# One gather per 512-edge group, kept in DRAM and reloaded for every node tile that visits it

### What does this kernel compute?

```python
# A, twice: graph attention (slope 0.2, self loops); once more with edge attributes and moments (slope 0.01)
e = leaky_relu(alpha_s[src] + alpha_d[dst])
w = exp(e - segment_max(e, dst)[dst])
out = segment_sum(w * h[src], dst) / segment_sum(w, dst)
# B, twice: gated convolution, then relu and batch norm
agg = segment_sum(sigmoid(k[dst] + q[src]) * v[src], dst)
# C: edge MLP with a maximum
e = relu(concat(x[dst], x[src] - x[dst]) @ W1.T + b1) @ W2.T + b2
agg = segment_max(e, dst)
```

### What does the change do?

GpSimd gathers each of the 196 groups once per pass, in order, into a ring of four slots apart from G (in the C pass, into the unused half of G's rows; in A and B the ring lies on the space of SO and HT, which only C uses). It waits only for the store of the slot's former group. SyncE stores each group to DRAM when its gathers have landed, waits for that store, and counts it in `landed`. ScalarE issues, ahead of its own stages, a load into G for every one of the 220 visits, from the group that the visit names, once the slot is free and the group is stored; it also takes over the loads of ROWB and of the resets. The visit list gets a second half with the group number. The source indices come straight from the input, turned on TensorE, in place of the records of the visits.

```diff
-KEPT = NG // 2
+NGP = -(-SPANS // U) * U
+assert NGP * Q <= -(-NG * Q // P) * P
...
-        kept_d = nc.dram_tensor("kept_d", [KEPT, P, Q * WT], f32)
+        tv_d = nc.dram_tensor("tv_d", [2 * VB, P], i32)
+
...
-        SO = sb("SO", [D, 2, Q * P])
+        SH = sb("SH", [P, 4 * Q * P])
+        SO = SH[0:D, 0:2 * Q * P].rearrange("p (a i) -> p a i", a=2)
+        RING = SH[:, :].rearrange("p (a q w) -> p a q w", a=U, q=Q)
...
-        HT = sb("HT", [D, 2, Q * P])
+        HT = SH[0:D, 2 * Q * P:4 * Q * P].rearrange("p (a i) -> p a i", a=2)
...
-        def direct(n, g):
-            return KINDS[n] != "A" or g.c % 2 == 0
-
         def rows_in(n, g):
 
-            if not direct(n, g):
-                return f"kept_in{g.slot}", ring(n, g, 16)
-            return f"rows_in{g.slot}", ring(n - 3 * (g.c % 2), g, 64)
-
-        FILLS = [-(-(KEPT - s) // U) for s in range(U)]
-
-        def ahead(n, g, per, a=0):
-            return g.rounds(per, n * FILLS[g.slot] * per + per + a * per)
-
-        def kept_all(e, n):
-            for s in range(U):
-                e.wait_ge(sem(f"kept_out{s}"), 16 * (n + 1) * FILLS[s])
+            return f"rows_in{g.slot}", ring(n, g, 16)
 
 
         def pool_pass(e, n):
             w = TW[n]
+            if n == 0:
+                e.wait_ge(sem("indices_made"), 2)
             e.wait_ge(sem("table_written"), 16 * TABLE_PARTS * (n + 1))
 
-            def fetch(v, slot, done):
+            for p in range(NGP):
+                if n + p >= U:
+                    e.wait_ge(sem(f"stored{p % U}"), 16 * (n * (NGP // U) + p // U))
                 for q in range(Q):
+                    c = p * Q + q
                     e.indirect_dma_start(
-                        out=G[:, slot, q, 0:w], out_offset=None, in_=tabs[n][:, :],
-                        in_offset=bass.IndirectOffsetOnAxis(ap=SRCI[:, v * Q + q:v * Q + q + 1], axis=0),
-                    ).then_inc(sem(done), 16)
-
-            if KINDS[n] == "A":
-                for a in range(KEPT):
-                    if a >= U:
-                        e.wait_ge(sem(f"kept_out{a % U}"), ahead(n, At(a), 16, a=-1))
-                    fetch(2 * a + 1, a % U, f"ahead_in{a % U}")
-                kept_all(e, n)
-            for v in range(NG):
-                if direct(n, At(v)):
-                    free, val = rows_free(n, At(v), -U)
-                    if val > 0:
-                        e.wait_ge(sem(free), val)
-                    fetch(v, v % U, f"rows_in{v % U}")
-
-        def act_ahead(e, n):
-
-            def keep(g):
-                gate(e, "act", sem(f"ahead_in{g.slot}"), ahead(n, g, 64))
-                e.dma_start(kept_d[bass.ds(g.times(1), 1), :, :].rearrange("o p (q w) -> p (o q) w", q=Q),
-                            G[:, g.slot, :, 0:WT]).then_inc(sem(f"kept_out{g.slot}"), 16)
-
-
-            steps(e, [(0, keep)], KEPT, after_head=(lambda: act_moments(e)) if n == 2 else None)
-            for s in range(U):
-                e.wait_ge(sem(f"ahead_in{s}"), 64 * (n + 1) * FILLS[s])
-
-        def sp_kept(e, n):
-
-            kept_all(e, n)
+                        out=fresh(n, p)[:, q, :], out_offset=None, in_=tabs[n][:, :],
+                        in_offset=bass.IndirectOffsetOnAxis(ap=SRCI[:, c:c + 1], axis=0),
+                    ).then_inc(sem(f"gathered{p % U}"), 16)
+
+        def fresh(n, p):
+            if KINDS[n] == "C":
+                return G[:, p % U, :, D:2 * D]
+            return RING[:, p % U, :, 0:TW[n]]
+
+        def sp_store(e, n):
+            w = TW[n]
+            for p in range(NGP):
+                k = n * (NGP // U) + p // U + 1
+                e.wait_ge(sem(f"gathered{p % U}"), 64 * k)
+                e.dma_start(held[w][p:p + 1, :, :].rearrange("o p (q w) -> p (o q) w", q=Q), fresh(n, p))\
+                    .then_inc(sem(f"stored{p % U}"), 16)
+                e.wait_ge(sem(f"stored{p % U}"), 16 * k)
+                e.sem_inc(sem("landed"), 1)
+
+        def act_load(e, n):
+            w = TW[n]
 
             def load(g):
-                if not direct(n, g):
-                    gate(e, "sp", sem("picked"), grp(n, g, a=-U))
-                    e.dma_start(G[:, g.slot, :, 0:WT],
-                                kept_d[bass.ds(half(g), 1), :, :].rearrange("o p (q w) -> p (o q) w", q=Q))\
-                        .then_inc(sem(f"kept_in{g.slot}"), 16)
-
-            steps(e, [(0, load)])
-
-
-        def sp_stream(e, n):
+                p = span_of(e, g)
+                free, val = rows_free(n, g, -U)
+                gate(e, "act", sem(free), val)
+                hold(e, sem("landed"), p + (n * NGP + 1))
+                e.dma_start(G[:, g.slot, :, 0:w],
+                            held[w][bass.ds(p, 1), :, :].rearrange("o p (q w) -> p (o q) w", q=Q))\
+                    .then_inc(sem(f"rows_in{g.slot}"), 16)
+            return load
+
+
+        def act_rows(e, n):
             w = 2 if KINDS[n] == "A" else 1
 
             def load(g):
-                gate(e, "sp", sem("ohT_ready"), grp(n, g, a=-U))
+                gate(e, "act", sem("ohT_ready"), grp(n, g, a=-U))
                 at = bass.ds(g.times(Q * P), Q * P)
                 e.dma_start(ROWB[:, g.slot, 0:w * Q * P].rearrange("p (r i) -> p r i", r=w),
                             rows_d[0:w, at].unsqueeze(0).to_broadcast([P, w, Q * P])).then_inc(sem(f"row_in{g.slot}"), 16)
+            return load
+
+        def act_resets(e):
 
             def load_resets(g):
-                gate(e, "sp", sem("scanned"), grp(0, g, a=-U))
+                gate(e, "act", sem("scanned"), grp(0, g, a=-U))
                 at = bass.ds(g.times(Q * P), Q * P)
                 e.dma_start(RSTB[:, g.slot, :].unsqueeze(1),
                             rows_d[2:3, at].unsqueeze(0).to_broadcast([D, 1, Q * P])).then_inc(sem(f"reset_in{g.slot}"), 16)
-
-            steps(e, [(0, load), (4, load_resets)] if KINDS[n] == "C" else [(0, load)])
+            return load_resets
 
...
-        def half(g):
-            return g.c // 2 if g.i is None else g.i * (U // 2) + g.c // 2
-
         def tile_of(e, g):
-            return e.value_load(TVR[0:1, bass.ds(g.times(Q), 1)], min_val=0, max_val=TILES - 1)
+            return e.value_load(TVR[0:1, bass.ds(g.times(1), 1)], min_val=0, max_val=TILES - 1)
+
+        def span_of(e, g):
+            return e.value_load(TVR[0:1, bass.ds(g.times(1, VP // Q), 1)], min_val=0, max_val=SPANS - 1)
...
-                steps(e, [(1, join), (1, fields)])
+                steps(e, [(0, act_load(e, n)), (1, join), (1, fields)])
...
-                steps(e, [(3, gates)])
+                steps(e, [(0, act_rows(e, n)), (1, act_load(e, n)), (3, gates)])
...
-                steps(e, [(4, hidden), (5, hT), (8, fields), (8, ends)])
+                steps(e, [(0, act_rows(e, n)), (1, act_load(e, n)), (4, act_resets(e)), (4, hidden), (5, hT), (8, fields), (8, ends)])
...
+            src, R0, R1 = A["src"], (VB - 1) * P * P, FULL * P
+            e.dma_start(SRC_P[:, 0:VB - 1, :], src[0:R0].rearrange("(k p i) -> p k i", p=P, i=P)).then_inc(sem("src_in"), 16)
...
+            e.wait_ge(sem("src_turned"), 1)
+            for h, (k0, k1) in enumerate(HALVES):
+                e.tensor_copy(SRCI[:, k0 * P:k1 * P], B[6 + h][:, 0:(k1 - k0) * P]).then_inc(sem("indices_made"), 1)
...
-                sp_stream(e, n)
-                if KINDS[n] == "A":
-                    sp_kept(e, n)
+                sp_store(e, n)
...
+                if n == 0:
+                    e.wait_ge(sem("rows_stored"), 48)
                 if KINDS[n] == "A":
-                    act_ahead(e, n)
+                    steps(e, [(0, act_rows(e, n))], after_head=(lambda: act_moments(e)) if n == 2 else None)
```

More of the change, by code:

```diff
@@ L42 @@
 REC = 6 * P
-NF = 11
-F_SRC, F_DREL, F_EREL, F_A0, F_A1, F_M, F_XW, F_SHI, F_W, F_SLO, F_S = range(NF)
+NF = 10
+F_DREL, F_EREL, F_A0, F_A1, F_M, F_SHI, F_XW, F_W, F_SLO, F_S = range(NF)
+V_SRC = F_S
 WT = D + 1
@@ L147, in build @@
         rows_d = nc.dram_tensor("rows_d", [3, VP * P], bf16)
-        tv_d = nc.dram_tensor("tv_d", [VB, P], i32)
-        kept_d = nc.dram_tensor("kept_d", [KEPT, P, Q * WT], f32)
+        tv_d = nc.dram_tensor("tv_d", [2 * VB, P], i32)
+        held = {w: nc.dram_tensor(f"held{w}_d", [NGP, P, Q * w], f32) for w in sorted(set(TW))}
         tabs = [nc.dram_tensor(f"tab{k}_d", [TILES * P, w], f32) for k, w in enumerate(TW)]
@@ L187, in build @@
         FLD = sb("FLD", [P, NF, VP])
-        TVR = sb("TVR", [1, VP], i32)
+        TVR = sb("TVR", [1, 2 * VP // Q], i32)
+        SRCI = sb("SRCI", [P, VP], u32)
         AS = sb("AS", [P, TILES])
@@ L221, in build @@
         TVP = tmp("TVP", [P, VB])
-        TVPI = tmp("TVPI", [P, VB], i32)
+        TVPI = tmp("TVPI", [P, 2, VB], i32)
+        SPF = tmp("SPF", [P, VB])
         CVF = tmp("CVF", [P, VB])
@@ L227, in build @@
         REC_S = flat(FLD)[:, 0:VB * REC].bitcast(i32).rearrange("p (v r) -> p v r", r=REC)
-        VF = tmp("VF", [P, NF - 1, VB, P])
```

(39 more changed lines are left out.)

### What did one profiled run look like?

The page is one execution under the profiler, slowest core; times in us unless marked ns, Lnnn a source line. Parts: engine busy times, 40 slices in busy tenths (PEclk is TensorE's granted clock), DMA queues, the critical chain, the costliest instruction groups (busy, mean ns, idle before and its releaser), DMA issues.

```text
span 7300.3 us, 168662 instructions
## 1 busy us (share of the span) xinstructions
PE 4494.4 (62%) x39928; PEld 3644.0 (50%) x39929; DVE 4148.0 (57%) x13344; ACT 797.1 (11%) x2725; POOL 5179.5 (71%) x5298
## 2 busy tenths in 40 slices
PE   3551677555177745437755555555555555999998
PEld 2441566444166635336655555544555553555554
DVE  7992555799155566435564444444444445777777
ACT  0000111000011100011110000000000001222222
POOL 2777677677677767767757777766777775777775
PEclk7555555555555555555555555555555555555555
DMA  4884222588322258822223232222222222222222
GB/s 102 169 168 83 46 53 53 118 169 169 46 53 53 50 117 189 156 47 53 53 54 78 78 78 78 78 69 73 78 78 78 78 78 52 64 65 65 65 65 51
DMA packets 848777, 610.66 MB, mean 84 GB/s; under 512 B 487176, under 2 KB 763504, under 8 KB 848687
## 3 DMA queue, kind: packets, MB, share of 16 engines
q1 hardware_dynamic: 498350, 328.23, 19.7%
q0 software_dynamic: 169520, 235.13, 16.2%
q10 hardware_dynamic: 180817, 46.36, 2.9%
HBM read 557.22 MB, written 54.42 MB: 84 GB/s over the span
## 4 chain that ended last, share of the span: by engine, by line
POOL 33%; issue 12%; DMA 5%; DVE 3%; DVEq 1%; PE 1%; ACT 0%; POOLq 0%; ACTq 0%
POOL G L309 33%; DMA G<-tab_d,FLD 5%; DVE OEF L696 1%; DVEq L386 1%; DVE MSG L728 0%; PE bank L1049 0%; PE bank L1116 0%; PE bank L1038 0%; PE bank L587 0%; DVEq L696 0%; DVE PR L720 0%; DMA tab_d<-TB 0%; DVE ACC L689 0%; DVE OT L378 0%; DVEq L689 0%
## 5 line engine op out<-in xcount | busy, mean ns | idle before, releaser
L309 POOL DMA_INDIRECT G<-tab_d,FLD x5280 | 5171.3, 979 | 2036.4 <-issue 1601.0
L587 PE MATMUL bank<-G,OEF 128*128 128x68 f32 x5280 | 1205.0, 423 | 466.2 <-DMA G<-tab_d,FLD 446.0
L587 PEld LDWEIGHTS bank<-G,OEF 128*128 128x128 f32 x5280 | 1150.5, 330 | 521.3 <-issue 521.0
L587 PE MATMUL bank<-MSG,OEF 128*128 128x64 f32 x3520 | 854.0, 424 | 665.5 <-DVE MSG L728 660.8
L587 PEld LDWEIGHTS bank<-MSG,OEF 128*128 128x128 f32 x3520 | 783.7, 328 | 723.4 <-issue 703.1
L696 DVE TENSOR_SCALAR OEF<-iotab,GF 128x128 f32<-128x128 bf16 (+1 forms) x3520 | 930.0, 340 | 190.4 <-issue 106.1
L720 DVE TENSOR_TENSOR PR<-bank,G 128x256 f32<-128x256 f32 x660 | 280.4, 425 | 1158.4 <-DMA G<-tab_d,FLD 1148.5
L401 PE MATMUL bank<-ATB,OT 128*128 128x25 bf16 x7920 | 522.4, 182 | 642.4 <-DVE OT L378 523.2
L571 PE MATMUL bank<-KS,OT 128*128 x7920 | 621.1, 240 | 346.0 <-DVE PR L720 289.5
L689 DVE TENSOR_TENSOR ACC<-ACC,bank 128x68 f32 (+1 forms) x1320 | 287.5, 218 | 899.5 <-PE bank L587 632.6
L401 PEld LDWEIGHTS bank<-ATB,OT 128*128 128x128 bf16 x7920 | 427.2, 105 | 691.5 <-issue 640.4
(11 more groups left out here) (287 smaller groups left out, 3443.8 us busy)
## 6 DMA issues: line engine op xcount, KB each, us to landing
ROWB<-rows_d SPq DMA_DIRECT2D x660, 256.0 KB
G<-tab_d,FLD POOLq DMA_INDIRECT x5280
ROWB<-rows_d SPq DMA_DIRECT2D x660, 128.0 KB
kept_d<-G ACTq DMA_DIRECT2D x330, 130.0 KB
G<-kept_d SPq DMA_DIRECT2D x330, 130.0 KB
OHC<-rows_d SPq DMA_DIRECT2D x220, 64.0 KB
tab_d<-TB SPq DMA_DIRECT2D x4, 512.0 KB, 3.2
tab_d<-TB SPq DMA_DIRECT2D x6, 227.5 KB, 4.3
```

What stands on the lines that cost most here:

```text
L309: e.indirect_dma_start(out=G[:, slot, q, 0:w], out_offset=None, in_=tabs[n][:, :], in_offset=bass.IndirectOffsetOnAxis(ap=SRCI[:, v * Q + ...
L587: mm = e.matmul(B[5 + g.par(2)][:, 0:w], OEF[:, g.par(2), q * P:(q + 1) * P], src(g, q), start=(q == 0), stop=(q == Q - 1))
```

### What were the times without the change?

| | |
|---|---|
| time, median of 3 | 7310.6 us (7309.26 to 7311.7) |
| profiled execution | 7303.58 us, span 7300.3 us |
| GpSimd busy | 5179.5 us, 71%; 5280 gathers of 5171.3 us, 979 ns each |
| TensorE busy | 4494.4 us, 62% |
| VectorE busy | 4148.0 us, 57% |
| ScalarE busy | 797.1 us, 11% |
| chain that ended last | POOL 33%, issue 12%, DMA 5% |
| DMA | 610.66 MB, mean 84 GB/s |
| granted TensorE clock | 0.5 in all but the first of 40 slices (0.7) |

### What was expected?

GpSimd's gathers were taken to bound the kernel. Savings of 242 us (B), 441 (A) and 35 (C), less 42 for the way through DRAM and 100 for serial stores, make 576: from 7310.6 to about 6735 us, range 6610 to 6960.

### Faster or slower?

Change in run time: -6.6%.

The changed kernel takes 6834.0 us (median of 4, 6830.12 to 6837.09) against 7311.15 us (median of 4) on the same chip: a ratio of 0.9343, 95% interval 0.933 to 0.9356, or 477 us less. The profiled executions have spans of 7300.3 us before and 6835.3 us after, 465 us less; what follows divides up these 465 us.

A forecast was written before the change was run, and what follows sets the result against it.

The forecast's parts named there:

- the cost of storing one group at a time: Score stretches of the three A passes: GpSimd waits for SyncE's one-by-one stores, charged 100 us in all.
- B passes: Two B passes: 96 fewer gathers at 1.26 us each save 121 us a pass, 242 us together.
- C pass: C pass: TensorE is busy 185 of 190 us, so only some 35 us can go before it bounds.
- A passes, the gathers: Three A passes: 121 us for fewer gathers plus 26 us for the pause around the segment maxima, 441 us together.
- The pause: Around the segment maxima in an A pass: 126 gathers where 147 fit, so 26 us saved per pass.
- the way through DRAM at a pass's end: After each pass's last gather: a store and a load add an estimated 7 us per pass, 42 us in all.
- The accumulation was said to keep up: Accumulation half of an A pass: TensorE needs 1.8 us a group, with about 500 us left after the scores.
- The way to a slower kernel: Every pass: serial stores over 6 us each bound 196 groups, time near 7400 us; slower given chance 0.06.

### Why was the prediction right?

The direction and its cause were right, and the time, 6834 us, lies within the range of 6610 to 6960 us, 99 us above the forecast 6735. The main cause of the outcome is the number of gathers: 784 a pass for 880, on an engine whose gathers bound every A and B pass before the change. With the 96 taken up again in each pass and all else left as changed, the kernel took 7416.8 us against 7337.7 us for the kernel before on that chip, so the gain was gone. The size of one term, the cost of storing one group at a time, was off by more than half. Point by point:

- **B passes.** The forecast was 96 gathers at 1.26 us, 121 us a pass, less 7 us for a last store and load: 228 us for two. Measured 109.4 + 112.7 = 222 us: GpSimd's gathers took 119 and 121 us less, and its idle time at the end of a pass grew by 9 us each time. The rate of the gathers did hold, 119 in 150 us, though the traffic more than doubled, and one store at a time was fast enough there.
- **C pass.** The forecast was 35 us before TensorE bounds it, less 7: 28. Measured 21.8. In the middle of the pass TensorE is busy 150.00 of 150 us, and the chain that ended last runs through nothing else there:

```profile
by line: PE bank L603 39.1%; PE bank L597 17.6%; PE bank L617 15.6%; PE bank L562 15.1%; PE bank L609 12.5%
```

- **A passes, the gathers.** The forecast was 121 us for the gathers and 26 for the pause around the segment maxima, less 7: 420 us for three, before the cost of the stores. In a kernel that lets up to three stores be in flight, and is otherwise the changed one, the A passes are 137, 138 and 115 us shorter than before the change, 390 in all. The pause was sized well: GpSimd's idle time there was 17.1 and 9.3 us. What was too small is the way through DRAM at a pass's end, put at 7 us: GpSimd's idle time at the ends of the A passes grew by 12, 14 and 11 us with the change, and by 17, 17 and 25 us with the stores in flight, where a group can be loaded only after the store of the group two later has been issued. In the third pass another step was off. The accumulation was said to keep up at 1.8 us a group, which is TensorE's busy time (134 of 185 us for 74). With its waits for VectorE it took 150 / 70 = 2.1 us, at 1.8 us busy (127.68 of 150 us), and once the stores no longer bind, it ends after the gathers.
- **A passes, the serial stores: the term that was mis-sized.** The forecast charged 100 us for SyncE's storing one group at a time while the scores load the DMA engines. The mechanism was right, and its size was 158 us: with the wait for a store put off to that of the group two earlier, the kernel took 0.9127 of the time of the kernel before instead of 0.9343 (6697.5 us against 7337.7 us on one chip), and the three A passes were 43.5, 49.4 and 65.4 us shorter. A store of 130 KB took 5.9 us in the first pass's scores, with 0.5 us to issue it: 6.4 us a group. With stores in flight GpSimd fills a group there in 5.6 us in the first two passes (316 gathers in 440 us, four to a group) and in 5.3 us in the third (335 gathers in 440 us). GpSimd's waits for stores before the change, 13 times for 9.7 us in the third pass's scores, came from a ring with up to four in flight and hid how long each one is. The Trainium skill, DMA: Bandwidth & Descriptors, section Rules for kernel authors, has the rule that this part of the change goes against: issue a DMA early and wait on its semaphore late. The runs agree with it, by these 158 us.
- **Preparation.** It was left out of the sum, and takes 10.4 us more. Half of that is VectorE, which now first waits for the source indices and converts them, and begins to count the tiles' beginnings at 15.3 us instead of 9.9.

In all: 320 us forecast for the A passes against 231.5 measured, of which the stores are 58 and the ends of the passes with the late third accumulation some 30; 228 against 222 for B; 28 against 22 for C; 0 against -10 for the preparation. The way to a slower kernel, stores that take over 6 us in every pass and bound the groups, came about only where the scores run, with 6.4 us a group: a store took 5.9 us there and 3 to 4 us elsewhere, below the 5 us of a group.

### What carries over to other kernels?

When one engine's instructions follow each other with no wait, their number is the price: 96 gathers a pass, at a rate that held under twice the traffic, gave the gain to within a few per cent in the two B passes. A store that is waited for before the next is issued has its landing time as the period of the loop, so compare that time, in the busiest stretch that it will run in, with the producer's period; a ring of slots ahead of such a loop does not help. And for each stage ask which engine comes next: in C it was TensorE after 22 us of a possible 121.

### What did the runs show of the hardware?

How long SyncE waited for one store to land, by stretch of the kernel after: 393.4 / 67 = 5.9 us for 130 KB with the DMA engines 0.85 busy (150:590), 415.8 / 106 = 3.9 us for the same 130 KB at 0.66 (650:1200), and 590.6 / 187 = 3.2 us for 256 KB at 0.65 in the first B pass (3600:4560):

```profile
SPq L326 <- DMA held_d<-SH: 590.6, 187, 4.2
```

So the store with twice the bytes was the faster one. In the B pass a partition's 2048 bytes lie in one piece, in the A passes they are four pieces of 260 bytes; whether that or the other traffic is the reason no run here tells. The Trainium skill, DMA: Bandwidth & Descriptors, section Anatomy of one DMA — SWDGE (gpsimd) path, puts about 2.0 us of fixed time on a DMA that GpSimd issues and most of it on the receipt of the write, with the bytes at 436e3 per us on top. An estimate from that page for 256 KB is 2.6 us. Issued by SyncE, the kernel before's writes of 256 KB to the table took 2.6 us from issue to landing, while the stores among other traffic took 3.2 us.

A gather's own time goes with VectorE's load more than with that of the DMA engines. In the kernel before it was 145.30 us / 131 = 1109 ns in the scores of the first pass (365:550), with VectorE 0.90 and the DMA engines 0.87 busy, and 136.99 us / 142 = 965 ns in those of the third, with VectorE 0.62 and the DMA engines 0.90 busy:

```profile
2740.00:2920.00 180.00, 102.52 (x2286) 91.17 (x2286) 111.01 (x382) 0.00 (x0) 136.99 (x142) 0.50 0.90 189
```

In the kernel after it was 1082 and 984 ns in the same two, and 946 ns in the accumulation of the third. The Trainium skill, GPSIMD Engine Reference, section Key points, says that GpSimd shares its SBUF interfaces with VectorE, and that they contend where a VectorE instruction runs in a 2-port mode or has two inputs in SBUF; the trace agrees in direction, and no run here varied VectorE's work alone.
